# First attention's probabilities: split on GpSimd and VectorE and turned by DMA, in place of TensorE transposes

### What does this kernel compute?

```python
def attn(x, Wq, Wk, Wv, Wo, gq, gk):        # x: 4 x 256 x 256, after layernorm
    q = rms_norm((x @ Wq).reshape(4, 256, 16, 128), gq)
    k = rms_norm((x @ Wk).reshape(4, 256, 4, 128), gk)
    v = (x @ Wv).reshape(4, 256, 4, 128)
    k = jnp.repeat(k, 4, axis=2)
    v = jnp.repeat(v, 4, axis=2)
    attn = jnp.einsum('bqhd,bkhd->bhqk', q, k) * 128 ** -0.5
    attn = jnp.where(causal, attn, -jnp.inf)
    attn = jax.nn.softmax(attn, axis=-1)
    out = jnp.einsum('bhqk,bkhd->bqhd', attn, v).reshape(4, 256, 2048)
    return out @ Wo
x = x + attn(layernorm(x), ...)
x = x + cross_attn(layernorm(x), ctx_2048, ...)
x = x + ffn(layernorm(x), ...)
```

### What does the change do?

For each unit GpSimd now writes the normalised probabilities, scaled by PS, as fp16 into `p_parts`, and VectorE writes beside them what this rounding left out. One DMA transpose per unit, issued from SyncE's queue, turns both parts into `pT`, which TensorE reads in the product with V. The TensorE transposes, the two copies out of `ps_t` and the bank itself go; the bank becomes a fourth buffer of scores. `p_parts` and `pT` have NP = 3 buffers. The product with V moves from three to PLAG = 4 iterations behind the scores, and with it the two copies of its result; the last output projection moves by one slot. VectorE scales the sum of each row by 1 / PS ahead of its reciprocal. In SyncE's queue, three loads of the cross-attention stand between the turns of units 42 and 43. `k_sq` shares the memory of `k_work`.

```diff
...
     ones_sq = sb("ones_sq", [P, P], F32)
+    NP = 3
     with ExitStack() as selfmem:
         def sbs(name, shape, dt):
...
         q_ms = sbs("q_ms", [P, 2, QT, H], F32)
         rq = sbs("rq", [P, 2, QT, H], F32)
-        k_sq = sbs("k_sq", [P, KV, HD], BF16)
+        k_sq = k_work[:, 0, :].bitcast(BF16).rearrange("p (h d) -> p h d", h=KV)
         k_ms = sbs("k_ms", [P, 2, KV], F32)
         rk = sbs("rk", [P, 2, KV], F32)
...
         esum = sbs("esum", [P, 4, 2], F32)
         rsum = sbs("rsum", [P, 4, 2], F32)
-        pT_hi = sbs("pT_hi", [P, 2, 4 * P], F16)
-        pT_lo = sbs("pT_lo", [P, 2, 4 * P], F16)
+        p_parts = sbs("p_parts", [P, NP, 4 * S], F16)
+        pT = sbs("pT", [P, NP, 4 * QT, P], F16)
         oT_hi = sbs("oT_hi", [P, H, S], F16)
         oT_lo = sbs("oT_lo", [P, H, S], F16)
...
     big = [pb(f"big{i}", [P, 2, 512], F32) for i in range(3)]
     bank = [big[2][:, 0, :], big[2][:, 1, :]] + [pb(f"bank{i}", [P, 512], F32) for i in (2, 3)]
-    ps_s = [big[0][:, 0, :], big[0][:, 1, :], big[1][:, 0, :]]
-    ps_t = big[1][:, 1, :]
+    ps_s = [big[0][:, 0, :], big[0][:, 1, :], big[1][:, 0, :], big[1][:, 1, :]]
     ring = [bank[0], bank[1], bank[3]]
     ps_o = bank[2]
...
     exp_done = sem("exp_done")
     rsum_ready = sem("rsum_ready")
-    probs_ready = sem("probs_ready")
-    probs_turned = sem("probs_turned")
-    pT_hi_ready = sem("pT_hi_ready")
-    pT_ready = sem("pT_ready")
+    p_hi_ready = sem("p_hi_ready")
+    p_parts_ready = sem("p_parts_ready")
+    p_turned = [sem(f"p_turned{i}") for i in range(NP)]
     pv_done = sem("pv_done")
     oT_hi_ready = sem("oT_hi_ready")
...
                 slots[s0 + 7 + j].append(("R", q0 + j))
         slots[s0 + 13].append(("Y", b * QT))
-        slots[min(s0 + UNITS + 4, NU + 3)].append(("Y", b * QT + 1))
+        slots[min(s0 + UNITS + 5, NU + 4)].append(("Y", b * QT + 1))
     side = {s: [] for s in range(NU + 6)}
...
             eng.wait_ge(read_by[kind], n + (2 if kind == "qs1" else 1))
+    PLAG = 4
+
+    def p_turned_wait(eng, s):
+
+        eng.wait_ge(p_turned[s % NP], 16 * (s // NP + 1))
+
     def unit(s):
         b, u = divmod(s, UNITS)
...
         sp.dma_start(w2_sb[:, :, 0:FH], w2.rearrange("(k p) h -> p k h", p=P)).then_inc(lx["w2"], 16)
+        def p_turn(s):
+
+            _, _, _, K = unit(s)
+            sp.wait_ge(p_parts_ready, s + 1)
+            if s >= NP:
+                sp.wait_ge(pv_done, s - NP + 1)
+            sp.dma_start_transpose(pT[:, s % NP, 0:4 * K // P, :], p_parts[:, s % NP, 0:4 * K]).then_inc(p_turned[s % NP], 16)
+
+        for s in range(NU - 21):
+            p_turn(s)
         sp.wait_ge(ring_filled, turn["Q", PREPS - 1] + 1)
         sp.dma_start(wkv_sb[:, :, :], xWkv.rearrange("(k p) n -> p k n", p=P)).then_inc(lx["wkv"], 16)
         sp.dma_start(ctx_sb[:, :, :], ctx_2048.rearrange("b (q p) d -> p (b q) d", p=P)).then_inc(lx["ctx"], 16)
         sp.dma_start(bkv_sb[:, :], xbkv.rearrange("(a n) -> a n", a=1).to_broadcast([P, 2 * D])).then_inc(lx["bkv"], 16)
+        for s in range(NU - 21, NU):
+            p_turn(s)
         for n in range(NX):
             sp.wait_ge(levels_ready, n + 1)
...
             _, _, _, K = unit(s)
             pool.wait_ge(rsum_ready, s + 1)
-            p = probs[:, s % 4, :, 0:K]
-            pool.tensor_tensor(p, p, rsum[:, s % 4, :].unsqueeze(2).to_broadcast([P, 2, K]),
-                               ALU.mult).then_inc(probs_ready, 1)
+            if s >= NP:
+                p_turned_wait(pool, s - NP)
+            hi = p_parts[:, s % NP, 0:2 * K].rearrange("p (i k) -> p i k", i=2)
+            pool.tensor_tensor(hi, probs[:, s % 4, :, 0:K], rsum[:, s % 4, :].unsqueeze(2).to_broadcast([P, 2, K]),
+                               ALU.mult).then_inc(p_hi_ready, 1)
         def ln2_pow(t):
...
             act.wait_ge(ebias_ready, s + 1)
             if s >= 4:
-                act.wait_ge(probs_turned, s - 3)
+                act.wait_ge(p_parts_ready, s - 3)
             for i in range(2):
                 h = 2 * pair + i
-                ins = act.activation(probs[:, s % 4, i, 0:K], ps_s[s % 3][:, i * K:(i + 1) * K], ACT.Exp,
+                ins = act.activation(probs[:, s % 4, i, 0:K], ps_s[s % 4][:, i * K:(i + 1) * K], ACT.Exp,
                                      bias=ebias[:, s % 4, i:i + 1], scale=rq[:, b % 2, qt, h:h + 1],
                                      accum_out=esum[:, s % 4, i:i + 1])
             ins.then_inc(exp_done, 1)
-
-        def pT_hi_copy(s):
-
-            b, qt, pair, K = unit(s)
-            act.wait_ge(probs_turned, s + 1)
-            if s >= 2:
-                act.wait_ge(pv_done, s - 1)
-                act.wait_ge(pT_ready, s - 1)
-            act.activation(pT_hi[:, s % 2, 0:2 * K], ps_t[:, 0:2 * K], ACT.Copy, scale=PS).then_inc(pT_hi_ready, 1)
         def oT_hi_copy(s):
...
         for it in pro[1:]:
             item(it)
-        for s in range(NU + 3):
+        for s in range(NU + PLAG):
             if 1 <= s < NU + 1:
                 exps(s - 1)
-            if s >= 3:
-                oT_hi_copy(s - 3)
-            if 2 <= s < NU + 2:
-                pT_hi_copy(s - 2)
+            if s >= PLAG:
+                oT_hi_copy(s - PLAG)
             for k, t in side[s]:
                 if k == "wo":
...
             if s >= 4:
                 dve.wait_ge(ebias_ready, s - 3)
-            dve.tensor_reduce(negmax[:, s % 4, :], ps_s[s % 3][:, 0:2 * K].rearrange("p (h k) -> p h k", h=2),
+            dve.tensor_reduce(negmax[:, s % 4, :], ps_s[s % 4][:, 0:2 * K].rearrange("p (h k) -> p h k", h=2),
                               AX.X, ALU.max, negate=True).then_inc(negmax_ready, 1)
...
             dve.wait_ge(exp_done, s + 1)
             if s >= 4:
-                dve.wait_ge(probs_ready, s - 3)
+                dve.wait_ge(p_hi_ready, s - 3)
+            after(dstep(dve.tensor_scalar(esum[:, s % 4, :], esum[:, s % 4, :], 1 / PS, None, ALU.mult)))
             dve.reciprocal(rsum[:, s % 4, :], esum[:, s % 4, :]).then_inc(rsum_ready, 1)
-        def pT_copy(s):
+        def p_lo(s):
             b, qt, pair, K = unit(s)
-            dve.wait_ge(probs_turned, s + 1)
-            if s >= 2:
-                dve.wait_ge(pv_done, s - 1)
-            dve.wait_ge(pT_hi_ready, s + 1)
-            dve.scalar_tensor_tensor(pT_lo[:, s % 2, 0:2 * K], ps_t[:, 0:2 * K], PS, pT_hi[:, s % 2, 0:2 * K],
-                                     ALU.mult, ALU.subtract).then_inc(pT_ready, 1)
+            dve.wait_ge(rsum_ready, s + 1)
+            dve.wait_ge(p_hi_ready, s + 1)
+            if s >= NP:
+                p_turned_wait(dve, s - NP)
+            for i in range(2):
+                hi, lo = (p_parts[:, s % NP, (2 * c + i) * K:(2 * c + i + 1) * K] for c in range(2))
+                ins = dve.scalar_tensor_tensor(lo, probs[:, s % 4, i, 0:K], rsum[:, s % 4, i:i + 1], hi, ALU.mult, ALU.subtract)
+            ins.then_inc(p_parts_ready, 1)
         def oT_copy(s):
...
             if 1 <= s < NU + 1:
                 recips(s - 1)
-            if 3 <= s < NU + 3:
-                oT_copy(s - 3)
             if 2 <= s < NU + 2:
-                pT_copy(s - 2)
+                p_lo(s - 2)
+            if PLAG <= s < NU + PLAG:
+                oT_copy(s - PLAG)
             for it in slots.get(s - 1, []):
                 if it[0] == "K":
...
             b, qt, pair, K = unit(s)
-            if s >= 3:
-                pe.wait_ge(exp_done, s - 2)
+            if s >= 4:
+                pe.wait_ge(exp_done, s - 3)
             pe.wait_ge(q_ready, PAIRS * b + pair + 1)
             pe.wait_ge(kT_ready, QT * b + qt + 1)
             for i in range(2):
                 h = 2 * pair + i
-                o = ps_s[s % 3][:, i * K:(i + 1) * K]
+                o = ps_s[s % 4][:, i * K:(i + 1) * K]
                 for c, k in ((0, kT_hi), (0, kT_lo), (1, kT_hi)):
                     pe.matmul(o, q_parts[:, b % 2, c, h, qt * P:(qt + 1) * P], k[:, b % 2, h // REP, 0:K],
                               start=(c == 0 and k is kT_hi), stop=(c == 1))
-                ins = pe.matmul(ps_s[s % 3][:, i * K + qt * P:(i + 1) * K], identB[:, :], mask[:, :], start=False, stop=True,
+                ins = pe.matmul(ps_s[s % 4][:, i * K + qt * P:(i + 1) * K], identB[:, :], mask[:, :], start=False, stop=True,
                                 skip_group_check=True)
             ins.then_inc(scores_ready, 1)
-        def transposes(s):
+        def pv(s):
             b, qt, pair, K = unit(s)
-            pe.wait_ge(probs_ready, s + 1)
-            if s:
-                pe.wait_ge(pT_ready, s)
-            for kb in range(qt + 1):
-                for i in range(2):
-                    o = (kb * 2 + i) * P
-                    ins = pe.transpose(ps_t[:, o:o + P], probs[:, s % 4, i, kb * P:(kb + 1) * P], identF[:, :])
-            ins.then_inc(probs_turned, 1)
-
-        def pv(s):
-
-            b, qt, pair, K = unit(s)
```

(17 more changed lines are left out.)

### Where does the old version spend its time?

How to read it: one execution, slowest core, us unless ns; L and a number is a source line. 1 busy time by engine, 2 the same in 40 slices (tenths; PEclk the granted TensorE clock), 3 DMA queues, 4 the chain that set the end, 5 groups by cost and what they waited for, 6 DMA issues and landing times.

```text
span 598.8 us, 12144 instructions
## 1 busy us (share of the span) xinstructions
PE 467.6 (78%) x4022; PEld 329.2 (55%) x4022; DVE 420.6 (70%) x808; ACT 408.5 (68%) x1116; POOL 195.5 (33%) x359
## 2 busy tenths in 40 slices
PE   3788998989899988878667766768776576665887
PEld 1556885889678966556434343434444343433445
DVE  5778858685768576795688786877687776775644
ACT  5698977587858764775259677776767586776432
POOL 2355544254425543453112131212121211221433
PEclk9999999999999988999775676765566666756889
DMA  8640000000000300000049777776777687878001
GB/s 277 198 142 2 2 2 2 2 2 2 2 1 2 124 2 2 1 2 1 0 70 178 137 132 137 141 133 105 151 128 140 120 125 133 144 141 147 1 18 53
DMA packets 145405, 46.39 MB, mean 77 GB/s; under 512 B 135916, under 2 KB 143168, under 8 KB 145344
## 3 DMA queue, kind: packets, MB, share of 16 engines
q1 hardware_dynamic: 145344, 45.63, 37.8%
HBM read 11.01 MB, written 1.05 MB: 20 GB/s over the span
## 4 chain that ended last, share of the span: by engine, by line
PE 35%; issue 31%; DVE 14%; POOL 9%; ACT 7%; DMA 2%; POOLq 0%; DVEq 0%; SPq 0%; ACTq 0%
PE big L1490 6%; PE big L1420 5%; POOL xbias L632 4%; PE bank L1533 4%; PE big L1726 3%; PE big L1651 3%; DVE xmax L1205 2%; PE big L1505 2%; PE big L1520 2%; PE bank L1420 2%; DVE pT_lo L1016 2%; PE bank L1742 2%; PE bank L1597 1%; ACT probs L758 1%; PE big L1477 1%
## 5 line engine op out<-in xcount | busy, mean ns | idle before, releaser
L873 ACT ACTIVATE stage<-big,xbias,xq_scale 128x1024 uint16<-128x1024 f32 x128 | 153.7, 1202 | 76.3 <-POOL xbias L632 75.0
L1205 DVE TENSOR_REDUCE xmax<-big 128x1 f32<-128x1024 f32 x128 | 152.8, 1219 | 60.1 <-PE big L1651 60.0
L1651 PE MATMUL big<-q_parts,q_rows 96*128 96x512 bf16 x256 | 118.1, 562 | 18.9 <-ACT q_rows L821 12.4
L1698 PEld LDWEIGHTS bank<-xnT_hi,stage 128*128 128x128 f16 x1024 | 53.7, 110 | 86.5 <-issue 75.7
L632 POOL TENSOR_SCALAR xbias<-xmax,xq_scale 128x1 f32<-128x1 f32 x128 | 36.8, 287 | 195.5 <-DVE xmax L1205 192.5
L561 POOL TENSOR_TENSOR probs<-probs,rsum 128x256 f32<-128x256 f32 (+1 forms) x64 | 53.0, 828 | 96.4 <-DVE rsum L1007 96.3
L1698 PE MATMUL bank<-xnT_hi,stage 128*128 128x16 bf16 x1024 | 49.7, 177 | 26.8 <-DVE z L1314 22.3
L758 ACT ACTIVATE probs<-big,ebias,rq 128x128 f32<-128x128 f32 (+1 forms) x128 | 64.7, 519 | 2.3 <-DVE ebias L999 2.1
L1505 PE MATMUL big<-kT_hi,q_parts 128*128 128x128 f16 (+1 forms) x256 | 46.1, 247 | 0.0
L778 ACT ACTIVATE oT_hi<-bank 128x256 f16<-128x256 f32 x64 | 25.1, 393 | 30.2 <-PE bank L1533 30.2
L1533 PE MATMUL bank<-pT_hi,v_hi 128*128 128x256 f16 x96 | 27.1, 282 | 23.3 <-DVE pT_lo L1016 23.1
(11 more groups left out here) (231 smaller groups left out, 1202.6 us busy)
## 6 DMA issues: line engine op xcount, KB each, us to landing
stage<-in_L_attn_Wq SPq DMA_DIRECT2D x4, 512.0 KB, 7.8
q_parts<-in_L_attn_Wo SPq DMA_DIRECT2D x1, 2048.0 KB, 15.7
stage<-stage SPq DMA_TRANSPOSE x128, 3.2
stage<-in_L_ffn_w SPq DMA_DIRECT2D x2, 640.0 KB
ctx_sb<-in_ctx SPq DMA_DIRECT2D x1, 1024.0 KB, 6.3
out<-x_sb SPq DMA_DIRECT2D x8, 128.0 KB, 1.7
x_sb<-in_x SPq DMA_DIRECT2D x1, 768.0 KB, 10.6
stage<-in_L_ffn_w SPq DMA_DIRECT2D x1, 682.0 KB, 6.3
```

The source lines that it names most:

```text
L873: act.activation(levels[:, n % LV, :], ps_x[n % NXB][:, :, :].rearrange("p a b -> p (a b)"), ACT.Exp, bias=xbias[:, n % 4, :], scale=xq_sc ...
L1205: dve.tensor_reduce(xmax[:, n % 4, :], ps_x[n % NXB][:, :, :].rearrange("p a b -> p (a b)"), AX.X, ALU.max, negate=True).then_inc(xmax_rea ...
L1651: ins = pe.matmul(ps_x[n % NXB][:, c, :], q_rows[:, t % 2, h, :], k_rows[:, h // 2, c * 512:(c + 1) * 512], start=True, stop=True)
L1698: ins = pe.matmul(ps_z[:, h * XD:(h + 1) * XD], levelsT[:, n % LT, k, :].bitcast(F16), v_levels[:, k, h * XD:(h + 1) * XD], start=(k == 0) ...
```

### How fast was the old version?

| | us |
|---|---|
| median of 3 runs | 596.62 |
| lowest, highest | 596.43, 601.62 |
| profiled execution, its own time | 601.28 |
| profiled execution, span from first to last instruction | 598.8 |

### What did the forecast say?

In the first attention the transpose loop paced light stretches and ScalarE was nearly full in heavy ones; VectorE was next limit. Five heavy and seven light stretches gave 26 us, less 6: 577 us, 8 in 10 between 558 and 598.

### What happened to the run time?

Run time went up by 6.2%.

| | before | after |
|---|---|---|
| median, us | 597.42 | 638.06 |
| lowest, highest | 596.43, 601.62 | 632.53, 639.52 |
| span of the profiled execution | 598.8 | 635.2 |
| first row maximum to last oT_hi (first attention) | 29.1 to 293.6, 264.5 | 28.8 to 327.5, 298.7 |
| DVE busy, whole span | 420.6 | 473.1 |

The changed kernel is slower by a ratio of 1.0622, 95% interval 1.0573 to 1.0672, measured beside each other on one chip. The first attention is 34.2 us longer, and that is nearly all of the difference of the spans.

What follows compares the result with a forecast made beforehand.

Steps and rivals of the forecast that it cites:

- VectorE rises by 17 us: First attention: two half-column low-part operations add 0.1 us per unit, scaling 165 ns; about 0.27 us per unit, 17 us in all.
- VectorE as the next limit: First attention: with the loop gone, VectorE, up about 0.27 us per unit, sets the pace next.
- the old loop: First attention, light stretches: transposes into one PSUM bank, pT_hi on ScalarE, pT_lo on VectorE, then product with V, set the pace.
- light stretches: First-attention stretches of 20 us with no engine full (VectorE 12.2 us busy); some seven, each to give about 3 us.
- The scaling: First attention, VectorE: the new scaling ahead of the reciprocal was to cost another 165 ns.
- the sum: First attention: five heavy and seven light stretches give 26 us, less 6 for the start and loads among the turns.
- a heavy stretch: First-attention stretch that also prepares the next batch; to reach some 17.5 busy us and give 1 us of 20.
- TensorE's relief: First attention: removing 192 fp32 transposes spares TensorE about 22.8 us of weight loads, partly in time idle anyway.
- The rival, the latency that does not hide: First attention: queued chain stalls TensorE at light units, clock falls, stage grows 12 us, about 608 us; slower by over 1%: 0.11.

### Why was the prediction wrong?

The forecast was 577 us, 558 to 598, with 77% for faster; the changed kernel took 638.06 us, a ratio of 1.0622. The main cause is that GpSimd's multiply and VectorE's two operations for the low part (p_lo) were set to run at the same moment, and that they then hold each other up, VectorE by far the more. Swapping two steps in VectorE's program, p_lo ahead of the reciprocal that releases GpSimd, changed no work and took the kernel from 638.06 to 614.06 us, 24 us. The distance to the kernel before, measured beside each, fell from 40.6 us (597.42) to 15.0 (599.07).

- **The step that failed: VectorE rises by 17 us.** It was said that the operation for the low part in the kernel before (pT_lo), as two operations on half the columns, would cost 0.1 us more per unit. This was taken from an operation that read PSUM and SBUF. In the changed kernel both inputs lie in SBUF. Of the two operations of one unit the first took 483 ns and the second 1259, from 164.2 us to just after the end of GpSimd's multiply (163.96 plus 1.24 us). On the mean a 128x256 operation took 852 ns, and 491 once the order was swapped; a 128x128 one 542, and 347. VectorE's busy time rose by 52.5 us over the whole kernel (420.6 to 473.1); with the order swapped it was 446.6, so that 26.5 us of the rise came of the meeting. The prediction asked how long each operation takes and not who runs beside it. The Trainium skill states the rule, on the page "SBUF — State Buffer", under "Who interferes with whom": a VectorE instruction with two SBUF inputs contends with a GpSimd instruction that reads SBUF. The traces agree, with 1259 ns against 483, and with 0.42 us unchanged beside the multiply for oT_lo, which has one input in PSUM.
- **VectorE as the next limit: right in part.** It was placed behind the old loop with room to spare in light stretches. Over the eight units 24 to 31, which have 256 keys, it went from 19.9 us of work in 29.5 to 27.4 in 31.3, where 0.27 us more per unit had been forecast, some 2 us. Of the 3.9 us that it was idle there, 3.3 lay in front of two operations that wait for TensorE. But VectorE was not full over the whole stage: it worked 230.5 us of 280, and 23.0 of the idle time lay in front of the seven operations that add TensorE's output projection to x. With the order swapped, the eight units of 256 keys took 28.2 us, less than the 29.5 before; units 16 to 23, of 128 keys, took 35.2, more than their 32.2 before, with VectorE at work for 27.9 of them.
- **The terms of the sum without the meeting.** Even undisturbed, the two operations took 0.88 us of start to end for 256 keys and 0.61 for 128, against 0.69 and 0.41 for pT_lo, so 0.2 us more per unit, twice the estimate; VectorE's rise was then 26.0 us (420.6 to 446.6), against 17. The scaling was sized rightly at 165 ns (168 measured); without it the kernel fell from 614.06 to 608.24 us. With half of p_lo left out as well, the kernel took 599.85 us; VectorE had 177.1 us of work in 40 to 290 us, against 180.0 before, and the stage took 256.8 us against 264.5. So even without the rise of VectorE the change gave 7.7 us in the stage, where the sum had 20 (26 less 6) with that rise counted: the 1 us that a heavy stretch of 20 was to give and the 3 of a light one were set too high as well.
- **TensorE's relief: real, and smaller than the weight loads.** The prediction put what the transposes cost TensorE at about 22.8 us of weight loads, partly in idle time. With 192 fp32 transposes that nothing reads added to the kernel with the swapped order, the time rose from 614.06 to 624.2 us, so that this relief is worth some 10 us.
- **The rival, the latency that does not hide: it named the wrong cause.** It gave 608 us, the right side, through TensorE's stalls and a falling clock. The stalls are there (48.7 us in front of the product with V), and the granted clock in the stage fell from 0.99 (40 to 290 us) to 0.92 (40 to 320 us). But with the DMA transposes left out the kernel still took 635.16 us, and with the swapped order 612.96 against 614.06; TensorE was waiting for VectorE. A transpose landed in 3.0 us, where 3.2 had been read from the cross-attention, and hid but for a few us at most (2.9 by these medians, with intervals that overlap).
- **What stays open.** With the swapped order the kernel is at 614.06 us, 15 us above its kernel before (599.07). The scaling accounts for 5.8 of these, and half of p_lo for 8.4 more, 4.2 us of late start not counted. About 5.7 us of the profiled execution lie elsewhere: the cross-attention, whose program is the same, took 250.8 us from the start of the first of ScalarE's 128 passes that write its levels to the start of the last, in the changed kernel and with the swapped order alike, against 245.1 before. The granted clock was 0.59 in 335 to 575 us of the changed kernel, against 0.62 in 305 to 545 before. In the kernel with half of p_lo this took 249.8 us at a clock of 0.62, so the clock alone does not explain it; the cause stays open. So does what paces the units of 128 keys, where the swapped order still lost time with no engine full. How much of the loss the lower clock in the first attention itself adds was not separated either: it fell as TensorE waited, 0.83 in the stretch from 160 to 180 us.

### What carries over to other kernels?

When work moves from PSUM to SBUF on VectorE, look at what GpSimd does at that moment, not only at the duration of each: the order of two steps in one engine's program can decide whether the other engine starts into it, and here it was worth 24 us of 638. Before taking work from TensorE in a software pipeline, add up VectorE per unit, small operations too; 64 of 168 ns cost some 6 us here. When an engine waits for a transfer, take the transfer out before blaming its latency.

### What did the runs show of the hardware?

A scalar_tensor_tensor on VectorE with both tensors in SBUF took 483 ns for 128x256 when it began ahead of GpSimd's 128x512 multiply from SBUF, and 1259 ns when it began with the multiply under way; the multiply itself took 1237 ns on the mean, and 1039 where the two did not meet. Each is held up by the other, in turn: the multiply, released 0.14 us into the first operation, took 0.2 us longer, and the second operation ended 0.28 us after it. The Trainium skill, on the page "SBUF — State Buffer", under "SBUF: two separate sides", has it that whichever of the two starts first gets the shared port pair for the whole instruction and the other fully blocks. The trace agrees in kind: the multiply, which came second, was lengthened, and the second operation ended only after the multiply. The recorded durations do not show a block of full length: the multiply ran beside the first operation for 0.34 us and grew by 0.2, and the second operation ended 0.28 us after the multiply where one takes 0.48 undisturbed. A tensor_scalar with one fp32 input in SBUF, xn, was hit as well: 0.40 us alone, 0.97 beside the multiply. Undisturbed, the operation with both inputs in SBUF took 491 ns for 256 columns, against 414 for pT_lo with the same number of columns, one input in PSUM and a constant in place of the scalar per row; which of the two differences costs the 77 ns was not tried.
